# Part of a difference pass moved behind a direct pass, the third bank's squares, sums and splits put first, and seed copies ahead of roots

**Trace summary.** One profiled execution on the slowest core, in us unless ns is written; L12 is line 12 of the kernel. 1 busy time (PEld: TensorE's weight loads), 2 busy tenths in 40 slices (PEclk: granted clock), 3 DMA queues, 4 the chain that ended last, 5 costly groups with the idle time before them and its releaser, 6 DMA issues.

```text
span 2777.8 us, 165861 instructions
## 1 busy us (share of the span) xinstructions
PE 2598.4 (94%) x73582; PEld 1460.9 (53%) x73582; DVE 1923.5 (69%) x3515; ACT 1635.7 (59%) x2903; POOL 268.1 (10%) x183
## 2 busy tenths in 40 slices
PE   1889999999999999999999999999999799997969
PEld 0445545556565555555555555555555355543524
DVE  5557866776676676666676766767866677777874
ACT  1566767767777777777777777776767411120300
POOL 0000011111000000000000000001200031221020
PEclk9999999999999999999999999999999899999979
DMA  5999979998999999889999999988878220001304
GB/s 143 260 281 253 224 179 300 287 242 210 233 252 245 259 248 234 214 219 243 256 255 248 250 224 233 231 212 194 210 186 210 85 76 1 1 1 39 86 27 167
DMA packets 142540, 535.97 MB, mean 193 GB/s; under 512 B 15864, under 2 KB 15896, under 8 KB 140824
## 3 DMA queue, kind: packets, MB, share of 16 engines
q1 hardware_dynamic: 142488, 535.27, 74.0%
HBM read 467.44 MB, written 67.77 MB: 193 GB/s over the span
## 4 chain that ended last, share of the span: by engine, by line
PE 86%; DVE 7%; DMA 4%; issue 2%; ACT 1%; POOL 1%; SPq 0%; DVEq 0%; ACTq 0%
PE pc L1341 24%; PE pc L1326 21%; PE py L1369 11%; PE pc L1436 8%; PE pn L1356 8%; PE pw L1356 4%; PE pc L1519 3%; DMA patch<-planes_x 3%; PE pc L1554 2%; PE pw L1328 1%; PE pn L1328 1%; DMA patch<-planes_d 1%; DVE bst L823 1%; DVE X L1128 1%; PE py L1436 1%
## 5 line engine op out<-in xcount | busy, mean ns | idle before, releaser
L1341 PE MATMUL pc<-patch,fwx 64*32 64x512 f16 x24576 | 788.0, 380 | 21.3 <-issue 11.9
L936 DVE TENSOR_TENSOR sqr<-sqr,sqi 128x512 f32<-128x512 f32 x768 | 517.6, 705 | 417.2 <-ACT sqi L718 379.2
L1326 PE MATMUL pc<-patch,fwx 64*32 64x512 f16 x12288 | 728.0, 379 | 46.5 <-DMA patch<-planes_x 42.0
L1341 PEld LDWEIGHTS pc<-patch,fwx 64*32 64x32 f16 x24576 | 388.2, 92 | 322.3 <-issue 41.3
L1326 PEld LDWEIGHTS pc<-patch,fwx 64*32 64x32 f16 x12288 | 373.5, 91 | 348.0 <-issue 128.4
L944 DVE TENSOR_TENSOR mhl<-mag,mhl 128x512 f16<-128x512 f32 x768 | 536.1, 698 | 26.4
L727 ACT ACTIVATE mag<-sqr 128x512 f32<-128x512 f32 x768 | 484.1, 631 | 7.7 <-DVE sqr L936 7.1
L942 DVE CAST mhl<-mag 128x512 f16<-128x512 f32 x768 | 330.0, 430 | 213.2 <-ACT mag L727 210.6
L710 ACT ACTIVATE pc<-pc 128x512 f32<-128x512 f32 x512 | 298.0, 582 | 273.0 <-PE pn L1328 223.9
L1356 PE MATMUL pw<-patch,fwx 64*32 64x512 f16 x6144 | 438.4, 382 | 2.2 <-issue 2.2
L1356 PE MATMUL pn<-patch,fwx 64*32 64x512 f16 x6144 | 438.1, 382 | 0.0
(11 more groups left out here) (192 smaller groups left out, 2604.4 us busy)
## 6 DMA issues: line engine op xcount, KB each, us to landing
patch<-planes_d SPq DMA_DIRECT2D x512, 545.0 KB, 6.6
patch<-planes_x SPq DMA_DIRECT2D x256, 545.0 KB, 6.4
planes_d<-HL SPq DMA_DIRECT2D x16, 714.0 KB
HL<-basis SPq DMA_DIRECT2D x32, 256.0 KB, 2.6
out<-X SPq DMA_DIRECT2D x32, 256.0 KB, 2.0
X<-xt SPq DMA_DIRECT2D x24, 256.0 KB, 13.1
wload<-ibasis SPq DMA_DIRECT2D x6, 1024.0 KB, 8.3
planes_d<-HL SPq DMA_DIRECT2D x16, 374.0 KB
```

Of the source, the lines that this page charges most:

```text
L936: nc.vector.tensor_tensor(sqr[:, i, :], sqr[:, i, :], sqi[:, i, :], ALU.add).then_inc(power_done, 1)
L1326: nc.tensor.matmul(quadrant(re_bank[ri], half, img), fwx[rows, wt, 4 + 2 * kt + ri, :], moving, start=first, stop=kt == wt == 1)
L1341: last = nc.tensor.matmul(quadrant(bank, half, img), fwx[64 * t:64 * t + 64, wt, 2 * kt + ri, :], window(buf, img, t, half, h, 4 * kt + (0 ...
```

**Starting point.**

| what | value |
|---|---|
| median of three runs | 2782.56 us (2776.37 to 2783.66) |
| the profiled execution, its time | 2780.03 us |
| its span | 2777.8 us |
| mean granted TensorE clock | 0.981 |
| TensorE busy | 2598.4 us (94%) |
| VectorE busy | 1923.5 us (69%) |
| ScalarE busy | 1635.7 us (59%) |
| TensorE's share of the chain that ended last | 86% |
| idle ahead of the matmuls of line 1326 (even pass) | 46.5 us, 42.0 of it ended by a transfer |
| idle ahead of the matmuls of line 1341 (difference pass) | 21.3 us |
| idle ahead of the matmuls of line 1369 (mix) | 10.1 us, 9.0 of it ended by the w1x copy |

**Computes.**

```python
feat = conv(xr, kern, padding=[(7, 7), (7, 7)])      # 15x15 real and imaginary filters, each channel alone
feat = feat.reshape(Bb, C, SO, 2, Hh, Ww)            # SO = 24
mag = jnp.sqrt(feat[:, :, :, 0] ** 2 + feat[:, :, :, 1] ** 2)
...
y = jnp.einsum('oc,bchw->bohw', w1, mag) + b1
...
x = x + _L0_conv_ref(_gn(x), L0_conv_filters, L0_conv_w1, L0_conv_b1)
```

**Change tried.** The second difference pass is cut in two: its second half (kt = 1) is issued behind the second direct pass, so that the mark C_ALL now comes ahead of Y_IM. ScalarE squares the third pair between the first four banks' two halves, the sums, roots and splits run in the order third, first, second, and each of the first two roots follows a seed copy instead of going ahead of it. The first count of square_done is 2 instead of 1, so the second even pass no longer waits for the last square; the seed does.

```diff
+ORDER = (2, 0, 1)
-X_RE, X_IM, Y_RE, C_HALF, Y_IM, C_ALL = range(1, MARKS + 1)
+X_RE, X_IM, Y_RE, C_HALF, C_ALL, Y_IM = range(1, MARKS + 1)
...
-                sp.wait_ge(conv_done, t * MARKS + (b * NQ * CQ * MARKS + C_ALL))
+                sp.wait_ge(conv_done, t * MARKS + (b * NQ * CQ * MARKS + Y_IM))
...
             def seed(t, ri):
                 act.wait_ge(conv_done, t * MARKS + (AHEAD + X_RE + ri))
+                act.wait_ge(square_done, t * TILES0 + 2)
                 nc.scalar.activation(odd_bank[ri], re_bank[ri], ACT.Identity).then_inc(seeded, 1)
             def squares(t):
...
+                act.wait_ge(conv_done, t * MARKS + (AHEAD + C_ALL))
+                nc.scalar.activation(sqr[:, 2, :], c_bank[0], ACT.Square).then_inc(c_read, 1)
+                nc.scalar.activation(sqi[:, 2, :], c_bank[1], ACT.Square).then_inc(square_done, 1)
                 act.wait_ge(conv_done, t * MARKS + (AHEAD + Y_IM))
                 nc.scalar.activation(sqi[:, 0, :], re_bank[1], ACT.Square).then_inc(square_done, 1)
                 nc.scalar.activation(sqi[:, 1, :], odd_bank[1], ACT.Square).then_inc(square_done, 1)
-                act.wait_ge(conv_done, t * MARKS + (AHEAD + C_ALL))
-                nc.scalar.activation(sqr[:, 2, :], c_bank[0], ACT.Square).then_inc(c_read, 1)
-                nc.scalar.activation(sqi[:, 2, :], c_bank[1], ACT.Square).then_inc(square_done, 1)
...
             def advance(t):
+                seed(t + 1, 0)
                 root_of(t, 0)
-                seed(t + 1, 0)
+                seed(t + 1, 1)
                 root_of(t, 1)
-                seed(t + 1, 1)
                 root_of(t, 2)
...
             def powers(t):
                 for i in range(TILES0):
-                    ve.wait_ge(square_done, t * TILES0 + (i + 2))
+                    ve.wait_ge(square_done, t * TILES0 + (i + 3))
+                    p = ORDER[i]
...
-            nc.tensor.sem_inc(square_done, 1)
+            nc.tensor.sem_inc(square_done, 2)
...
-            def difference_pass(buf, ri):
+            def difference_pass(buf, ri, kts=(0, 1)):
-                for kt in range(2):
+                for kt in kts:
...
-                difference_pass(buf, 1)
+                difference_pass(buf, 1, (0, ))
                 pe.wait_ge(conv_done, t * MARKS + (AHEAD + C_HALF))
                 nc.tensor.sem_inc(passed, 1)
                 direct_pass(buf, 1)
+                difference_pass(buf, 1, (1, ))
```

More of the change, by code:

```diff
@@ L719, in squares @@
                 nc.scalar.activation(sqi[:, 1, :], odd_bank[1], ACT.Square).then_inc(square_done, 1)
-                act.wait_ge(conv_done, t * MARKS + (AHEAD + C_ALL))
-                nc.scalar.activation(sqr[:, 2, :], c_bank[0], ACT.Square).then_inc(c_read, 1)
-                nc.scalar.activation(sqi[:, 2, :], c_bank[1], ACT.Square).then_inc(square_done, 1)
             def root_of(t, i):
                 act.wait_ge(power_done, t * TILES0 + (i + 1))
-                nc.scalar.activation(mag[:, i, :], sqr[:, i, :], ACT.Sqrt).then_inc(mag_done, 1)
+                nc.scalar.activation(mag[:, ORDER[i], :], sqr[:, ORDER[i], :], ACT.Sqrt).then_inc(mag_done, 1)
             def advance(t):
+                seed(t + 1, 0)
                 root_of(t, 0)
-                seed(t + 1, 0)
+                seed(t + 1, 1)
                 root_of(t, 1)
-                seed(t + 1, 1)
                 root_of(t, 2)
@@ L934, in powers @@
                 for i in range(TILES0):
-                    ve.wait_ge(square_done, t * TILES0 + (i + 2))
-                    nc.vector.tensor_tensor(sqr[:, i, :], sqr[:, i, :], sqi[:, i, :], ALU.add).then_inc(power_done, 1)
+                    ve.wait_ge(square_done, t * TILES0 + (i + 3))
+                    p = ORDER[i]
+                    nc.vector.tensor_tensor(sqr[:, p, :], sqr[:, p, :], sqi[:, p, :], ALU.add).then_inc(power_done, 1)
             def split(t, i):
@@ L941, in split @@
                 ve.wait_ge(mag_done, done)
-                nc.vector.tensor_copy(mhl[:, 0, i, :], mag[:, i, :]).then_inc(mag_hi, 1)
+                nc.vector.tensor_copy(mhl[:, 0, ORDER[i], :], mag[:, ORDER[i], :]).then_inc(mag_hi, 1)
                 ve.wait_ge(mag_hi, done)
-                ins = nc.vector.tensor_tensor(mhl[:, 1, i, :], mag[:, i, :], mhl[:, 0, i, :], ALU.subtract)
+                ins = nc.vector.tensor_tensor(mhl[:, 1, ORDER[i], :], mag[:, ORDER[i], :], mhl[:, 0, ORDER[i], :], ALU.subtract)
                 if i == TILES0 - 1:
@@ L1345, in difference_pass @@
                                         skip_group_check=True)
-                last.then_inc(conv_done, 1)
+                if kts[-1] == 1:
+                    last.then_inc(conv_done, 1)
             def direct_pass(buf, turn):
```

**Effect.** The edit cost 0.6% of the run time.

The changed kernel took 2799.67 us (median of six runs, 2795.62 to 2804.31) against 2783.79 us for the kernel before on the same chips. The ratio is 1.006, with a 95% interval of 1.0043 to 1.0077: slower by 16 us.

The account below looks back on a forecast made before the run. The prediction took TensorE to bound the convolution loop, with neither changed wait binding. Gains of 3 us and 1.6 us at the 16 group ends gave 2782.6 - 4.6 = 2778 us, range 2764 to 2800.

Parts of the forecast that it names:

- TensorE is the bound, only waits can give or take time: Convolution loop, 256 bodies of about 8.1 us: all matmuls kept, TensorE line 1326 almost never idle, so only waits matter.
- The body's start gets looser: Next body waits for the third bank's first square, about 0.97 us earlier; should not bind, perhaps 1.6 us at group ends.
- w1x ends at 6.39, the slack falls to 0.43 us, and the mix doesn't wait: Mix piece starts at 6.82 us; w1x end moves from 5.32 to 6.39, slack from 1.50 to 0.43, not binding.
- The strongest way to slower: At the mix, TensorE fetches weights early, wants w1x over 0.43 us ahead, loses 0.1 us per body, 26 us: 2805 us.
- The group ends give back 4.6 us: 16 group ends: output without a root before the first seed, 0.2 us each, 3 us; body-start gaps of 0.1, 1.6 us.

**Why the prediction was wrong.**

The forecast was 2778 us, unchanged within 0.3% as the likeliest; measured were 2799.67 us, 0.6% more than the kernel before, just inside the upper end of the range.

**The main cause of the measured outcome** is the place of the roots on ScalarE: two of them now follow the second seed, so VectorE ends its splits and the w1x copy 1.06 us later (6.38 against 5.32 us after the body's start), and the mix on TensorE waits for that copy and for what stands behind it. With the seeds put ahead of the roots and nothing else changed, the kernel before goes from 2782.99 to 2804.4 us. With the roots put back ahead of the seeds, and the rest of the change kept, the changed kernel falls to 2780.46 us.

**"TensorE is the bound, only waits can give or take time": right.** A matmul takes 380 ns before and after, the clock is 0.981 and 0.982, and usual bodies, those not at a group's start, take 7.94 us wherever nothing waits.

**"The body's start gets looser": right in size, worth nothing.** The third pair's first square was to be 0.97 us earlier and is 0.96 us earlier (6.23 against 7.19 us). After it, the even pass of the second body of each pair starts some 0.7 us earlier, during the last matmuls of the mix, but the weight loads of its difference pass come no sooner, and the body still takes 7.94 us. With roots put back and this kept, the kernel took 0.999 of the time before (0.998 to 1.0). The old wait had cost next to nothing.

**"w1x ends at 6.39, the slack falls to 0.43 us, and the mix doesn't wait": the first number was right (6.38), the conclusion is the step that failed.** It took one ordinary body for all. VectorE clears py, the banks in which the mix adds up a group's output, once for each group: in the group's second body, behind w1x, and the mix needs the cleared py as well. In the kernel before that clear ended at 1020.92 us and the mix's first weight load came at 1021.04, 0.36 us later in its body than in a usual one: no slack at all, and the trace of before showed it. So the delay of w1x arrived at this mix nearly whole, and the three bodies at a group start take 1.0 us more (25.3 against 24.3 us). Moving the clear ahead of the splits took 13.4 us off the changed kernel and nothing that can be measured off the kernel before.

**The slack was also measured to the wrong mark.** It was counted to the chain's piece of the mix, at 6.82 us after the body's start at 1006.36. The mix's first weight load and first matmul in that body of the kernel before:

```profile
1012.74 1.24 PEld L1369 LDWEIGHTS py<-mhl,w1x 64*32 64x32 f16 x36
```

```profile
1012.96 1.30 PE L1369 MATMUL py<-mhl,w1x 64*32 64x512 f16 x32
```

That is 6.38 and 6.60 us after the start, which leaves 0.0 and 0.2 us behind a w1x that ends at 6.38. The Trainium skill, "TensorE: Matmul & The Clock Gate", in the section on the array of 16 sub-arrays, says that TensorE's queue can pull weight loads ahead of matmuls in flight. The trace agrees: the mix's first weights were loaded 0.22 us ahead of its first matmul as long as nothing held them.

The strongest way to slower in the prediction was that TensorE fetches these weights well ahead and loses 0.1 us in every body, 26 us. (It put that at 2805 us; 26 us on top of 2778 us are 2804.) The fetch was as far ahead as it said, but did no harm by itself. In the first body of each pair of the changed kernel the load came 0.07 us after the end of w1x (1051.84 us), and the body still took 7.94 us:

```profile
1051.62 0.22 DVE L957 COPY w1x<-w1hl 128x256 f16 x1
```

```profile
1051.91 0.73 PEld L1373 LDWEIGHTS py<-mhl,w1x 64*32 64x32 f16 x28
```

The 0.1 us were lost in the second body of each pair (8.03 against 7.94 us), in which TensorE checks a third semaphore, that of the cleared py, behind the late w1x. With the clear of py already early, moving that check ahead of the others took the kernel from 2786.27 to 2780.41 us, so this is worth about 6 us.

**"The group ends give back 4.6 us": mis-sized.** Of this, 3 us were to come from the output of a group, which no longer has a root between it and the first seed. In the kernel before that seed was late, but it held the first matmul of the difference pass by only 0.06 us (it came 2.68 us after the body's first matmul, 1016.98 and 1014.30 us, against 2.62 us in a usual one, 1008.98 and 1006.36 us), under 1 us for all groups. The other 1.6 us were to come from a gap of 0.1 us at the start of a body there. It did not close: the body that ends in it is 0.34 us longer than a usual one in the kernel before (8.28 against 7.94 us) and 0.37 us longer in the changed one (8.40 against 8.03 us).

The account by groups: the changed kernel loses 1.5 us in each of the ten steady ones, 1.0 of it at the group's start and the rest in the late mixes of the second bodies, and this is 15.6 of the 16.0 us. In the other six, where transfers hold TensorE as well, it loses 0.4 us together, though the long body stands behind the starts of the early ones too; why they are spared wasn't tried. With the clear and the third check both moved, the kernel with its seeds still ahead of the roots takes 2780.41 us, 0.9993 of the kernel before (0.9983 to 1.0003), so no other loss shows. Seeds ahead of roots alone cost 21 us, some 5 us more than the whole change, but the intervals overlap (1.0064 to 1.0107 and 1.0043 to 1.0077); whether the rest of the change gives something back stays open.

**What to carry to other kernels.**

Slack is read at the tightest body, not at a typical one: before a producer is moved later, look at each place where something else, a clear or a reset once in an outer loop, is queued behind it and awaited by the bounding engine. Measure the slack of a matmul to its first weight load rather than to its start in the chain. And of several waits in a row, the one that ends last belongs last, since the checks behind it are paid after it; here that was worth 6 us of 2786.

**What the hardware showed that was not expected.**

The checks of a semaphore are not free once they stand behind a late one: with the third check behind the late w1x, the first weight load came 0.32 us after its end; with it ahead of the others, 0.22 us; in bodies that have only two, 0.07 us. What takes the difference between 0.22 and 0.07 us wasn't tried.

Weight loads' busy share says little of the time here. The same 73582 loads of 91 to 93 ns were busy for 1460.9 us of the span before, 1805.2 us in the changed kernel and 1717.6 us in the kernel with the roots put back, which is as fast as the one before. Loads of different tiles run at the same time and are counted once, so the figure grows when they overlap less. The Trainium skill, "Perfetto Trace Analysis", in "Identifying the Most-Contended Engine", takes the summed time of the weight loads, divided by the window, as a measure of how close TensorE is to its peak. Summed here, an estimate from 73582 loads of about 92 ns, they are some 6770 us, over 2.4 times the span in either kernel, and the profile's own share rose from 53% to 65% while the kernel became slower. For such small tiles that load at the same time the measurement decides against reading either as closeness to the peak.
